# Attention started on the first key chunk alone, and the work behind the first block group reordered

**Profiler page.** One profiled execution on the slowest core, in us unless ns is written; L12 is line 12 of the kernel. 1 busy time (PEld: TensorE's weight loads), 2 busy tenths in 40 slices (PEclk: granted clock), 3 DMA queues, 4 the chain that ended last, 5 costly groups with the idle time before them and its releaser, 6 DMA issues.

```text
span 474.0 us, 11635 instructions
## 1 busy us (share of the span) xinstructions
PE 429.8 (91%) x4478; PEld 243.5 (51%) x4480; DVE 289.5 (61%) x795; ACT 369.3 (78%) x503; POOL 169.2 (36%) x166
## 2 busy tenths in 40 slices
PE   6996989999899999999999989999998779889893
PEld 6885233433454645546455434444344567776573
DVE  5799988814335334343252222367768999969946
ACT  2866999996788797887978989999993577778221
POOL 4059200030230320303200016777720677605771
PEclk9798799999999999999999989999999999999988
DMA  6302032179478788797880534222210366732122
GB/s 164 90 2 46 1 46 46 29 160 366 149 209 289 252 279 242 205 309 235 284 235 32 194 113 133 52 73 70 55 47 1 107 172 180 142 54 63 51 73 77
DMA packets 61424, 63.15 MB, mean 133 GB/s; under 512 B 16109, under 2 KB 42250, under 8 KB 61370
## 3 DMA queue, kind: packets, MB, share of 16 engines
q1 hardware_dynamic: 56644, 53.36, 36.7%
q0 software_dynamic: 4320, 8.86, 9.1%
q10 hardware_dynamic: 406, 0.20, 0.1%
HBM read 52.74 MB, written 7.01 MB: 126 GB/s over the span
## 4 chain that ended last, share of the span: by engine, by line
PE 41%; ACT 21%; DVE 19%; issue 10%; DMA 6%; POOL 3%; POOLq 0%; DVEq 0%; ACTq 0%
PE bank L1646 14%; ACT region_b L695 13%; PE scores L1632 6%; DMA region_b<-xn_rows,slot_token 4%; PE scores L1704 4%; PE scores L1692 3%; ACT xn L701 3%; PE bank L1714 2%; POOL region_b L538 2%; ACT L695 2%; PE bank L2009 2%; ACT L701 2%; PE bank L1669 2%; DVE region_a L1332 1%; PE scores L1999 1%
## 5 line engine op out<-in xcount | busy, mean ns | idle before, releaser
L695 ACT ACTIVATE region_b<-scores 128x1024 f32<-128x1024 f32 x256 | 241.2, 1053 | 35.1 <-PE scores L1632 34.2
L1646 PE MATMUL bank<-region_b 128*16 128x256 f32 x2048 | 138.6, 387 | 2.1 <-DVE av_out L990 1.9
L519 POOL DMA_INDIRECT region_a<-xn_rows,slot_token x32 | 32.5, 1014 | 154.7 <-DVE h_rows L1088 103.6
L1632 PE MATMUL scores<-region_b 32*128 32x512 f16 x512 | 71.8, 392 | 10.0 <-ACT region_b L695 6.9
L1646 PEld LDWEIGHTS bank<-region_b 128*16 128x16 f32 x2048 | 46.9, 96 | 58.7 <-issue 32.4
L1632 PEld LDWEIGHTS scores<-region_b 32*128 32x128 f16 x512 | 18.7, 91 | 69.7 <-ACT region_b L695 44.6
L538 POOL DMA_INDIRECT region_b<-xn_rows,slot_token x31 | 35.0, 1128 | 30.1 <-DVE slot_token L1281 21.0
L1088 DVE COPY h_rows<-scores 128x512 f32<-128x512 f32 x32 | 22.1, 692 | 24.7 <-PE scores L1692 24.7
L1104 DVE TENSOR_TENSOR slots_io<-bank,region_a 128x512 f32<-128x512 f32 x8 | 5.5, 692 | 51.1 <-PE bank L1714 51.1
L1692 PE MATMUL scores<-region_a,slots_io 128*64 128x512 f32 x128 | 32.8, 610 | 0.2
L1714 PE MATMUL bank<-region_a,xn 128*64 128x128 f32 x512 | 32.4, 280 | 0.4 <-issue 0.4
(11 more groups left out here) (315 smaller groups left out, 680.1 us busy)
## 6 DMA issues: line engine op xcount, KB each, us to landing
region_a<-in_L_ffn_w SPq DMA_DIRECT2D x64, 512.0 KB, 6.0
region_b<-in_L_ffn_W SPq DMA_DIRECT2D x31, 128.0 KB, 2.3
region_a<-in_L_ffn_b SPq DMA_DIRECT2D x17, 128.0 KB, 2.7
slot_out<-slots_io SPq DMA_DIRECT2D x8, 256.0 KB, 8.2
y_out<-region_b SPq DMA_DIRECT2D x7, 256.0 KB, 2.7
region_a<-in_L_attn_x SPq DMA_DIRECT2D x4, 256.0 KB, 4.4
xn_rows<-xn SPq DMA_DIRECT2D x1, 1024.0 KB, 5.1
region_a<-in_L_ffn_W SPq DMA_DIRECT2D x1, 1024.0 KB, 6.0
```

What stands on the lines that cost most here:

```text
L519: g.indirect_dma_start(ring_in[m % RING], None, xn_rows, bass.IndirectOffsetOnAxis(IDX[:, m:m + 1], 0), bounds_check=T - 1, oob_is_err=Tru ...
L695: a.activation(PR[:, n % PBUF, 2 * h:2 * h + 2, :], S[:, 2 * pair:2 * pair + 2, :], ACT.Exp, scale=SCALE).then_inc(s["exp_done"], 1)
L1632: last = mm(S[:, 2 * PAIR_OF[half] + j % 2], KT[head, hg, keys], QT[head, hg, BLK * c:BLK * c + BLK], start=True, stop=True)
L1646: last = mm(AV[32 * j:32 * j + VW, cols], VA[:, tile, HG * (g % NHG) + j, :], PR[:, st % PBUF, j, cols], start=(st == 0 and half == 0), st ...
```

**Old kernel.**

| what | before |
|---|---|
| time, median of 3 (lowest to highest) | 475.45 us (473.43 to 475.89) |
| the profiled execution's own time / its span | 475.74 us / 474.0 us |
| TensorE busy | 429.8 us (91%) |
| ScalarE busy | 369.3 us (78%), of it exponentials (L695) 241.2 us in 256 instructions |
| VectorE busy | 289.5 us (61%) |
| GpSimd busy | 169.2 us (36%) |
| chain that ended last, shares | TensorE 41%, ScalarE 21%, VectorE 19%, issue 10%, DMA 6%, GpSimd 3% |
| mean granted TensorE clock | 0.971 of full speed |

**Task.**

```python
xn = layernorm(x)                                   # x: (2, 1024, 128)
# block 0: attention, 16 heads of 8, q and k scaled to unit length
h = layernorm(xn) * ln_w + ln_b
q, k, v = split(h @ qkv_w.T + qkv_b)
q = q / max(norm(q), 1e-12); k = k / max(norm(k), 1e-12)
a0 = softmax(q @ k.T * sqrt(8)) @ v
a0 = xn + a0 @ out_w.T + out_b
# block 0: 64 experts, top 3, at most 64 tokens each, gelu, 128 -> 512 -> 128
m0 = moe64(xn)
x = x + a0 + m0
xn = layernorm(x)
# block 1: recurrent time mix (wkv scan over tokens) and 8 experts, top 2, relu, 128 -> 256 -> 128
x = x + time_mix(xn) + moe8(xn)
```

**Change tried.** Nothing that is computed changes, except that the late lengths' inverse square roots come from Newton steps. In the queue order:

- The scores no longer wait for the second chunk's keys. Those keys are turned by a transposing DMA, as the queries of that chunk already were, and step 4 waits for them.
- ScalarE loads the exponential's table earlier, and no longer makes the second chunk's high queries (GpSimd does), nor the square root of chunks 2 and 3's lengths (VectorE does, by Newton steps at step 9).
- VectorE copies the first accumulator out in the middle of the expert selection rather than after it; the second batch row's splits move from steps 7, 8 and 18 to steps 18, 24 and 25.
- GpSimd adds the output bias after the first four gathers.
- Behind the loop: the last block group uses another bank; GpSimd's order stays; VectorE's and ScalarE's pieces are reordered, and the last stores are cut in two.

```diff
@@ sync
-            sp.wait_ge(s["hi_q"], EARLY)
+            sp.wait_ge(s["hi_k"], EARLY)
+            sp.wait_ge(s["lo_k"], EARLY)
+            turn_by_dma(KT[:, :, BLK:2 * BLK], KSs[1], "keys_turned")
             sp.wait_ge(s["lo_q"], EARLY)
...
             sp.wait_ge(s["inverted"], 1)
-            sp.wait_ge(s["base_done"], 2 * NC)
+            sp.wait_ge(s["base_done"], NC)
...
-            for c in (0, 1, 3, 2):
...
+            for c in range(2):
+                sp.wait_ge(s["rows_done"], CH // 2 * (c + 1))
                 sp.wait_ge(s["fin_sb"], c + 1)
+                store_out(CH * c, CH * c + CH, out_done[0])
+            sp.wait_ge(s["rows_done"], 5)
+            sp.wait_ge(s["fin_sb"], 3)
+            store_out(2 * CH, 2 * CH + 2, out_done[0])
+            sp.wait_ge(s["acc_done"], E1)
+            sp.wait_ge(s["fin_sb"], NC)
+            store_out(CH * SPARSE, NT, out_done[1])
+            sp.wait_ge(s["rows_done"], 6)
+            store_out(2 * CH + 2, 3 * CH, out_done[1])
@@ gpsimd
+                if c == 0:
+                    pool.wait_ge(s["hi_q"], 1)
+                else:
                     late_squares(NC - 1)
+                    pool.wait_ge(s["qn_ready"], c + 1)
+                    link(g.tensor_copy(qs[:, :, 0:2, :], twice))
...
             for m in range(NPAIR):
+                if m == RING:
+                    add_output_bias()
@@ scalar
             norms(1)
+            a.activation(LEAD[:], EPS[:], ACT.Exp)
             value_rows(2)
             gate_cols(3)
             value_rows(3)
             high_keys(1)
+            queries_cols()
...
-            high_queries(1)
-            queries_cols()
-            act.wait_ge(s["late_sq"], NC - EARLY)
-            a.activation(NL[:], NL[:], ACT.Sqrt).then_inc(s["late_std"], 1)
...
             def block_rows(g):
+                bank = 4 if g == GROUPS - 1 else 7
@@ vector
             projected(3)
+            keys_cols(0)
+            low_keys(1)
             late_sums(2)
-            low_keys(1)
-            keys_cols(0)
             late_sums(3)
-            keys_cols(1)
+            def newton(dst, x, y, step):
+
+                link(v.tensor_scalar(y.bitcast(U32), x.bitcast(U32), 1, None, ALU.logical_shift_right))
+                link(v.tensor_scalar(y.bitcast(I32), y.bitcast(I32), -1.0, 1597463007.0, ALU.mult, ALU.add))
+                for i in range(3):
+                    link(v.scalar_tensor_tensor(step, y, -0.5, y, ALU.mult, ALU.mult))
+                    link(v.tensor_tensor(step, step, x, ALU.mult))
+                    last = v.scalar_tensor_tensor(y if i < 2 else dst, step, 1.5, y, ALU.add, ALU.mult)
+                    if i < 2:
+                        link(last)
+                return last
...
-            dve.wait_ge(s["kt_sb"], EARLY)
+            dve.wait_ge(s["kt_sb"], 1)
...
             link(v.tensor_tensor(MH[:], MH[:], EQ[:, 2], ALU.add))
+            evacuate(0)
...
-                if n == 7:
-                    late_split(2, 1)
-                if n == 8:
-                    late_split(2, 0)
+                if n == 9:
+                    late_lengths()
...
                 if n == 18:
-                    late_split(3, 1)
-                    late_split(3, 0)
+                    late_split(2, 1)
+                if n == 24:
+                    late_split(2, 0)
+                    late_split(3, 1)
+                if n == 25:
+                    late_split(3, 0)
...
             time_mix(3)
+            time_mix_out(2)
             top_gates(2)
             masked_gates(2)
             gate_parts(slice(ST_TILES, NT), CH)
-            time_mix_out(2)
             time_mix_end(2)
             mixed(1)
             time_mix_states(3)
+            accumulate(0)
             time_mix_out(3)
-            accumulate(0)
+            accumulate(1)
+            mixed(2)
             time_mix_end(3)
-            mixed(2)
-            accumulate(1)
             accumulate(2)
             rows_combined(0)
             accumulate(3)
             rows_combined(1)
+            rows_combined(2)
             accumulate(4)
             mixed(3)
+            rows_combined(3)
             accumulate(5)
-            rows_combined(2)
+            rows_combined(4)
             accumulate(6)
-            rows_combined(3)
             accumulate(7)
-            rows_combined(4)
             rows_combined(5)
@@ tensor
             warm(6, 10)
-            pe.wait_ge(s["hi_k"], 2)
-            pe.wait_ge(s["lo_k"], 2)
-            pe.wait_ge(s["kt_sb"], 1)
-            turn_halves(KSs[1], 0, "kt_ps")
-            warm(6, 16)
...
+                if half == 2 * CH:
+                    pe.wait_ge(s["keys_turned"], 16 * CH)
...
-            pe.wait_ge(s["kt_sb"], EARLY)
+            pe.wait_ge(s["kt_sb"], 1)
```

More of the change, by code:

```diff
@@ L174, in build @@
         TMPs = [TMP, carve(RB, 16384, 1024)]
-        KSs = [KS, carve(RB, 17408, 1024, F16).rearrange("p (n w d) -> p n w d", w=4, d=HD)]
-        QSs = [QS, carve(RB, 18432, 1024, F16).rearrange("p (n w d) -> p n w d", w=4, d=HD)]
         WL1 = carve(RB, 19456, 512).rearrange("p (j n) -> p j n", n=P)
@@ L279, in build @@
         late_q = [halves(hb[:, 1024:2048]), halves(MIO[:])]
+        KSs, QSs = [KS, late_k[1]], [QS, late_q[1]]
         XN2 = carve(STG, 0, 512).rearrange("p (t d) -> p t d", d=D)
@@ L310, in build @@
             var_ready std_ready xn_ready hvar_ready hstd_ready hscale_ready hn_ready w1_in wt_ps wt_sb xnt_ps xnt_sb hnt_ps ht_sb qkv_ps qkv_sb v_ps v_sb lg_ps lg_sb
-            sq_ready nq_ready ns_ready inv_ready kn_ready qn_ready hi_k hi_q lo_k lo_q kt_ps qt_ps kt_sb qt_sb late_in late_sq late_std late_split queries_turned late_turned
+            sq_ready nq_ready ns_ready inv_ready kn_ready qn_ready hi_k hi_q lo_k lo_q kt_ps qt_ps kt_sb qt_sb late_in late_sq late_scale late_split keys_turned queries_turned late_turned
             qk_ready exp_done av_done a_evac ep_ps ep_used top_ready gexp_ready mask_ready count_ready count_used slots_ready
@@ L449, in _, with store_out @@
                     load_blocks(g + WRING)
-            for c in (0, 1, 3, 2):
[L451 to L454, removed]
-                sp.wait_ge(s["fin_sb"], c + 1)
-                sp.dma_start(out_v[:, CH * c:CH * c + CH, :], BASE[:, CH * c:CH * c + CH, :]).then_inc(out_done[c % 2], 16)
-            for a in range(2):
-                sp.wait_ge(out_done[a], 16 * NC // 2)
+            def store_out(first, last_tile, done):
+                sp.dma_start(out_v[:, first:last_tile, :], BASE[:, first:last_tile, :]).then_inc(done, 16)
+            for c in range(2):
+                sp.wait_ge(s["rows_done"], CH // 2 * (c + 1))
+                sp.wait_ge(s["fin_sb"], c + 1)
+                store_out(CH * c, CH * c + CH, out_done[0])
[7 more added lines that the diff above has]
+            store_out(2 * CH + 2, 3 * CH, out_done[1])
+            sp.wait_ge(out_done[0], 16 * 3)
+            sp.wait_ge(out_done[1], 16 * 2)
         @block.gpsimd
@@ L493, in _ @@
                 g.tensor_tensor(qa, qa, NS[:, 0:64].unsqueeze(2).to_broadcast([P, CH * HEADS, HD]), ALU.mult).then_inc(s["qn_ready"], 1)
-                if c == EARLY - 1:
+                qs = QSs[c % 2]
+                twice = qa.unsqueeze(2).to_broadcast([P, CH * HEADS, 2, HD])
+                if c == 0:
+                    pool.wait_ge(s["hi_q"], 1)
+                else:
                     late_squares(NC - 1)
-                pool.wait_ge(s["hi_q"], c + 1)
-                qs = QSs[c % 2]
-                g.tensor_tensor(qs[:, :, 2:4, :], qa.unsqueeze(2).to_broadcast([P, CH * HEADS, 2, HD]), qs[:, :, 0:2, :],
+                    pool.wait_ge(s["qn_ready"], c + 1)
+                    link(g.tensor_copy(qs[:, :, 0:2, :], twice))
+                g.tensor_tensor(qs[:, :, 2:4, :], twice, qs[:, :, 0:2, :],
                                 ALU.subtract).then_inc(s["lo_q"], 1)
@@ L506, in _ @@
                 g.tensor_tensor(BASE[:, rows, :], X[:, rows, :], XN[:, rows, :], ALU.add).then_inc(s["base_done"], 1)
[L507 to L511, removed]
             pool.wait_ge(s["xn_out"], 16)
@@ L515, in _, with add_output_bias @@
             pool.wait_ge(s["late_split"], 2 * (NC - EARLY))
+            def add_output_bias():
+                for c in range(NC):
+                    rows = slice(CH * c, CH * c + CH)
+                    pool.wait_ge(s["base_done"], NC)
+                    g.tensor_tensor(BASE[:, rows, :], BASE[:, rows, :], out_b[:].unsqueeze(1).to_broadcast([P, CH, D]), ALU.add
+                                    ).then_inc(s["base_done"], 1)
             for m in range(NPAIR):
+                if m == RING:
+                    add_output_bias()
                 if m >= RING and m % RING == 0:
@@ L676, in _ @@
                 a.activation(dst, ps[bank][:, 0:n], ACT.Copy).then_inc(s["wt_sb"], 1)
-            high_queries(1)
-            queries_cols()
-            act.wait_ge(s["late_sq"], NC - EARLY)
```

(66 more changed lines are left out.)

**Effect.** New time over old: 1.0219, so slower.

The kernel became slower: 485.45 us (median of 4, 485.06 to 486.22) against 475.37 us (median of 4, 473.43 to 475.89) on the same chip. The ratio is 1.0219, with a 95% interval of 1.0190 to 1.0247, so about 10.1 us were lost. The profiled execution took 485.06 us, with a span of 483.0 us against 474.0 us.

What follows compares the result with a forecast made beforehand. Queue order was taken to bound attention's start, then VectorE; 4 us gained by the first expert product and 6 us at the end gave 475.45 - 4 - 6, about 465.5 us, range 460 to 471.

Steps and rivals of the forecast that it cites:

- near 105.5 us: Start of the experts: first expert product, at 109.72 us before, expected near 105.5 us, 4 us gained.
- the last splits near 96 us: Steps 24 and 25: last splits near 96 us, twelve transposes and first expert weights queued behind; gathers wait for the same splits.
- The longest way that the prediction weighed: Late splits, transposes and weight loads start experts at about 114 us, nothing gained at the end: about 479 us; slower 0.08.
- near 61 us, 8 us earlier: Attention's step 10: TensorE reached the counts behind it at 68.97 us; step 10 expected near 61 us, 8 us earlier.
- expected hardly to be waited for at step 4: Attention's start: second chunk's keys go by DMA, 5.40 us for four pieces, so step 4 should hardly wait.
- VectorE bounds: After attention's start VectorE bounds, copying the first accumulator only at 64.74 us; copying ahead of prefix sums brings step 10 earlier.
- as forecast (38.5 us): Start of attention: first exponential, at 44.76 us before, expected near 38.5 us, some 6 us earlier.
- The end: 6 us forecast: Behind the last expert: reordered row sums and the other bank bring the last sums near 464.5 us, 6 us gained.
- 464.5 us forecast: Kernel's end: VectorE's last row sums, at 470.67 us before, expected near 464.5 us with gathers keeping their rate.
- the gather at 461.38 us: Kernel's end: taken as the last gather of rows, with VectorE adding its last rows 8 us after it.
- not two: Behind the last expert: the new order takes two sets of row sums away, letting the experts' sums start earlier.

**Why the prediction was wrong.**

The prediction was 465.5 us, with faster as by far the likeliest (0.86); the kernel went from 475.37 to 485.45 us.

- **The main cause.** The splits of the second batch row's keys and queries (VectorE's rounding into a high and a low float16 half) were moved from steps 7, 8 and 18 of the attention loop to steps 18, 24 and 25. In the kernel before, that move alone cost 10.6 us (486.41 us against 475.80 us). Each split releases four transposing DMAs, which take about 1.3 us each in the sync engine's queue, one after another. Before, the last split ended at 93.3 us, and half of the transposes had run around 70 us, where that queue had nothing else. After, it ended at 104.5 us, sixteen transposes ran from 91.4 to 114.2 us, and the first expert bias, behind them in the same queue, was issued at 114.32 us and not at 102.08 us. TensorE stood for 10.9 us at step 30, where it turns that bias, ScalarE for 11.8 us, and the first expert product came at 123.87 us and not at 109.65 us.

- **The step that failed: the first expert product "near 105.5 us".** The prediction named the right things, the last splits near 96 us, twelve transposes and the weights behind them, but gave them almost no time. From the issue of the bias to the first product it took 7.6 us in the kernel before; by that, as an estimate, 105.5 us leaves about 2 us between the splits and the bias. Three things were longer. The last three splits began at 95.9 us and ended at 104.5 us, 8.5 us behind the 96 us. From there the queue took 9.8 us to the bias and not 2 us; it had taken 8.8 us in the kernel before, and twelve transposes ran back to back from 98.6 to 114.2 us. And from the bias to the first product it took 9.6 us and not 7.6 us. Together these make up the 18.4 us from 105.5 to 123.87 us, within rounding. The longest way that the prediction weighed came to 114 us for the first product, as an unlikely case. The real one was 10 us beyond that.

- **A second step failed: the counts behind step 10 "near 61 us, 8 us earlier".** These counts, which VectorE needs to place the tokens in their experts, came at 65.78 us (3.2 us earlier), those behind step 13 at 74.39 us against 74.16 us, and no head start was left for the splits at step 24. Three things stand against it in the rows. First, the second chunk's keys were expected hardly to be waited for at step 4, but let the scores start only at 46.10 us, after a wait of 1.4 us. So TensorE had no scores ahead of ScalarE, and with the granted clock at 0.50 (1.2 GHz) from 42 to 50 us the next three steps came 2.4 us apart where 1.85 us is the pace of ScalarE alone. The clock had fallen behind a stretch (38 to 42 us) in which TensorE was busy for 2.1 of 4 us; its mean from 38 to 60 us was 0.77 in both kernels. Second, VectorE stood for 8.01 us for the accumulator that it was to copy out in the middle of the expert selection. Third, the inverse lengths of the second batch row took 5.1 us by Newton steps in place of 2.1 us, ahead of the work on these places, for which TensorE then waited. What each of the three costs by itself was not tried. Nor is this the main cause: with the late splits alone in the kernel before, the counts came at 67.93 us and the loss was as large.

- **"VectorE bounds" was right, and its consequence was not drawn.** The first exponential came at 38.26 us, as forecast (38.5 us). With this early start kept and only VectorE's order of the first 26 steps put back, the kernel took 474.41 us. There the accumulator was copied out at 64.44 us against 64.66 us before, and TensorE waited 4.8 us for it. VectorE had come to those lengths 3.2 us earlier than before (56.73 us against 59.96 us), and the Newton steps, 3.0 us dearer, used that up. So a head start of 6.5 us on the exponentials was worth nothing there. A run with the early start and the old lengths was not made.

- **The end: 6 us forecast, 3.1 us measured.** With only the part behind the loop put into the kernel before, it took 472.97 us against 476.23 us. The forecast took the last sums and stores for the end. The sums did come as forecast, with the last from 463.8 us on (464.5 us forecast), and the stores 7.3 us earlier (the sync engine was through with them at 466.5 us against 473.8 us). But the program closed only behind GpSimd's drain, which ended 9.7 us behind the issue of its last gather of rows, before and after. It had been hidden with 1.4 us to spare; now it set the end, at 470.2 us, and kept 3.7 us of the gain. That last gather moved by 2.2 us only. Two readings were off: the gather at 461.38 us, which the prediction calls the last, is the last but one (the last was issued at 462.69 us, and the 8 us to the last sums fit that one), and the new order takes one set of row sums from behind the last expert, not two.

- **The sum.** Late splits alone cost 10.6 us and the end alone gives 3.1 us; that makes 7.5 us of the 10.1 us. The other 2.6 us were not taken apart by a run. With the splits alone put earlier in the kernel after, the kernel took 479.22 us, which also holds the work on the tokens' places, 5 us later.

- **Shortening the queue alone is no cure.** With the last chunk's eight transposes left out (its turned keys and queries set to zero, so its attention is left out), the kernel after still took 482.99 us: now the token gathers, released by the same last split and landing beside the weight loads, came last. With these gathers released by the first split as well it took 478.97 us, and the bias load followed the last split itself. Three things hang on the late splits: the transposes, the gathers, and the loads of bias and weights, which wait for the last split in their queue and go to the memory that the splits read. That is why moving the splits counted for so much and taking one dependant away for so little.

**What to carry to other kernels.**

Before work is moved later because its own consumer is late, list everything that its completion releases: here the consumer was step 64 of attention, but a transfer queue, the gathers and the weight loads hung on the same semaphore and were needed at step 30. A queue that runs transfers one after another is costed by its sum, from when its first entry can start to when the next stage's first load must start: here that load had half a microsecond of slack, and the last split came 11.2 us later. And an earlier start or end pays only as far as the next chain that was hidden behind it: VectorE's selection at the start, GpSimd's drain at the end.

**What the runs showed of the hardware.**

- A transposing DMA of one 128 by 512 float16 piece occupied the sync engine's queue for 1.27 us (median), 12 in a row for 15.6 us, and landed 2.5 us (median) after its issue. Putting half of them on a second queue looks like the way out and was not tried: the Trainium skill, in "DMA: Bandwidth & Descriptors", section "Silent corruption: two transposing streams in flight at once", says that transposes from two queues in flight together can silently corrupt both results, so the later queue must wait for the earlier one's completion. No run here shows it.

- When GpSimd's additions in memory ran beside VectorE's last split, the split's conversion took 1.67 us instead of 0.69 us and its subtraction 2.19 us instead of 1.23 us, and GpSimd's four additions 7.07 us instead of 4.92 us. The Trainium skill, in "SBUF — State Buffer", section "Who interferes with whom", says that a VectorE instruction with two inputs in SBUF contends with a GpSimd instruction that reads SBUF; this trace agrees for the subtraction, which has two such inputs.

- A gather of 128 rows that went out beside 4 MB of weight loads landed 7.82 us after its issue, and the three ahead of it took 7.5 us or more; in the kernel after, where the weight loads were issued behind them, the same four landed after 3.3 to 3.7 us.

- GpSimd's drain at the close of the program took 11.5 to 11.9 us in all eight kernels here. In the kernels before, after and with the end alone it ended 9.7 to 9.8 us behind the issue of the last indirect gather; in the latter two, stores that ended 3.7 us ahead of it gained nothing by that.

- After TensorE had stood from 106.1 to 117.0 us, its granted clock was at 1.2 GHz from 110 to 122 us, so the steps that led up to the experts ran at half the clock: from the turned bias to the first product it took 6.8 us after against 4.4 us before.
